# Graph attention over 8192 nodes: adjacency entries in transfers of two row tiles instead of one

**Profiler page.** One profiled execution on the slowest core, in us unless ns is written; L12 is line 12 of the kernel. 1 busy time (PEld: TensorE's weight loads), 2 busy tenths in 40 slices (PEclk: granted clock), 3 DMA queues, 4 the chain that ended last, 5 costly groups with the idle time before them and its releaser, 6 DMA issues.

```text
span 1247.2 us, 30657 instructions
## 1 busy us (share of the span) xinstructions
PE 1194.6 (96%) x11669; PEld 1172.8 (94%) x11669; DVE 1132.0 (91%) x1868; ACT 1136.8 (91%) x2012; POOL 301.3 (24%) x495
## 2 busy tenths in 40 slices
PE   7777999999999999999999999999999999999996
PEld 6667999999999999999999999999999999999996
DVE  8799999999999899999999899999999999999533
ACT  5896899999999899999999989999999999999995
POOL 3100013214141322314241422314231320413010
PEclk9987999999999999999999999999999999999998
DMA  9962879788979889898979889888989878896321
GB/s 231 186 141 52 152 153 168 142 167 156 181 137 173 156 152 174 152 174 156 164 140 181 162 144 165 156 175 150 166 158 169 162 143 172 153 170 127 52 44 26
DMA packets 198034, 186.55 MB, mean 150 GB/s; under 512 B 138432, under 2 KB 163072, under 8 KB 197888
## 3 DMA queue, kind: packets, MB, share of 16 engines
q0 software_dynamic: 44784, 138.17, 58.8%
q1 hardware_dynamic: 153104, 46.44, 21.1%
HBM read 281.02 MB, written 4.23 MB: 229 GB/s over the span
## 4 chain that ended last, share of the span: by engine, by line
PE 67%; issue 8%; ACT 8%; POOL 7%; DVE 5%; DMA 3%; SPq 0%; ACTq 0%; DVEq 0%; POOLq 0%
PE acc L959 56%; PE mb L944 11%; ACT mb L432 3%; ACT p_sb L445 2%; POOL s_sb L370 2%; POOL fs L381 2%; DMA s_sb<-in_adj_dram 1%; POOL fs L379 1%; POOL fs L382 1%; DMA mt<-sc 1%; DVE junk L644 1%; ACT ob L457 1%; POOL fs L380 1%; DVE sc L654 1%; DVE s_sb L546 1%
## 5 line engine op out<-in xcount | busy, mean ns | idle before, releaser
L959 PE MATMUL acc<-v,p_sb 128*128 128x129 f32 x8192 | 1027.4, 279 | 0.0
L959 PEld LDWEIGHTS acc<-v,p_sb 128*128 128x128 f32 x8192 | 956.5, 192 | 0.0
L644 DVE CUSTOM_DVE_ANT_0 junk<-s_sb,brow 128x2048 bf16<-128x2048 bf16 x248 | 565.5, 2280 | 0.0
L445 ACT ACTIVATE p_sb<-mb,pbias 128x512 f32<-128x512 f32 x640 | 430.1, 676 | 16.1 <-PE acc L959 11.8
L432 ACT ACTIVATE mb<-a8row,rbias 128x512 f32<-128x512 f32 x640 | 434.5, 679 | 0.0
L445 ACT ACTIVATE p_sb<-t_sb,bias 128x512 f32<-128x512 f32 x384 | 276.1, 719 | 63.0 <-DVE t_sb L717 41.5
L370 POOL DMA_DIRECT2D s_sb<-in_adj_dram x256 | 147.6, 600 | 673.0 <-PE mb L944 321.5
L944 PE MATMUL mb<-diag,s_sb 128*128 128x128 bf16 x3072 | 263.6, 220 | 19.2 <-DVE diag L701 9.1
L944 PEld LDWEIGHTS mb<-diag,s_sb 128*128 128x128 bf16 x3072 | 212.1, 98 | 36.8 <-ACT mb L432 19.6
L717 DVE SCALAR_TENSOR_TENSOR t_sb<-a8row,nb,mt 128x512 f32<-128x512 f32 x256 | 190.0, 744 | 1.2 <-ACT p_sb L445 1.2
L717 DVE SCALAR_TENSOR_TENSOR t_sb<-a8row,nb,mb 128x512 f32<-128x512 f32 x128 | 95.2, 744 | 61.1 <-PE mb L944 60.2
(11 more groups left out here) (121 smaller groups left out, 346.8 us busy)
## 6 DMA issues: line engine op xcount, KB each, us to landing
s_sb<-in_adj_dram POOLq DMA_DIRECT2D x256, 512.0 KB, 8.8
v<-in_x_dram SPq DMA_DIRECT2D x8, 512.0 KB, 7.2
a8row<-a_rows_dram SPq DMA_DIRECT2D x16, 256.0 KB, 3.8
ob<-in_x_dram POOLq DMA_DIRECT2D x15, 256.0 KB, 5.3
out_dram<-ob SPq DMA_DIRECT2D x15, 256.0 KB, 2.5
mt<-sc SPq DMA_TRANSPOSE x64, 4.7
xb<-in_x_dram SPq DMA_DIRECT2D x1, 256.0 KB, 3.7
out_dram<-ob SPq DMA_DIRECT2D x2, 128.0 KB, 1.8
```

The lines of the kernel that those rows point to most:

```text
L445: nc.scalar.activation(p_sb[:, g % 4, :], source, ACT.Exp, bias=offset).then_inc(exp_ok, 1)
L644: V.tensor_tensor_reduce(product, mask_at(item // R, r), brow[:, k * QW:(k + 1) * QW], 1.0, -1.0, ALU.mult, ALU.max, pm[:, r, k:k + 1]).th ...
L959: last = T.matmul(acc[:, c:c + DV], p_sb[:, g % 4, r * P:(r + 1) * P], v[:, col_of(g), :], start=(j == 0 and r % 2 == 0), stop=True, skip_ ...
```

**Timings so far.**

- time, median of 3 runs: 1251.63 us (1248.5 to 1253.15)
- the profiled execution: 1249.04 us, span 1247.2 us
- busy share: PE, DVE, ACT, POOL: 96%, 91%, 91%, 24%
- PE busy from 60 to 110 us: 33.05 of 50 us
- PE busy from 300 to 600 us: 297.43 of 300 us
- PE busy from 900 to 1100 us: 198.46 of 200 us
- share of the 16 transfer engines, 0 to 60 us: 0.98
- share of the 16 transfer engines, 300 to 600 us: 0.88

**Computes.**

```python
h = maximum(layernorm(x), 0)
x_tan = logmap0(h)                       # arctanh(norm) * h / norm
wh1, wh2 = x_tan @ a[:128], x_tan @ a[128:]
e = leaky_relu(wh1 + wh2.T, 0.2)
attention = softmax(where(adj > 0, e, -9e15), axis=1)
out = x + proj(expmap0(attention @ x_tan))
```

**Change tried.** A quarter's entries come in two transfers, each of two row tiles (2 x 128 rows of 2048 int32, 2 MB read, 1 MB written), and no longer in four of one row tile. There is one semaphore for each pair of row tiles, and whoever waits for a row tile waits for its pair. Nothing else differs.

```diff
-        adj_in = [sem(f"adj_in{i}") for i in range(QRING * R)]
+        adj_in = [sem(f"adj_in{i}") for i in range(QRING * R // 2)]
...
         def wait_entries(engine, item):
+
             q = item // R
-            engine.wait_ge(adj_in[item % (QRING * R)], 16 * (q // QRING + 1))
+            engine.wait_ge(adj_in[item // 2 % (QRING * R // 2)], 16 * (q // QRING + 1))
...
-                for r in range(R):
-                    G.dma_start(mask_at(q, r), adj[b * BLK + r * P:b * BLK + (r + 1) * P, k * QW:(k + 1) * QW]
-                                ).then_inc(adj_in[(q * R + r) % (QRING * R)], 16)
+                for r in range(0, R, 2):
+                    G.dma_start(mask_at(q, r, 2).rearrange("p (r c) -> p r c", c=QW),
+                                adj[b * BLK + r * P:b * BLK + (r + 2) * P, k * QW:(k + 1) * QW
+                                    ].rearrange("(r p) c -> p r c", p=P)
+                                ).then_inc(adj_in[(q * R + r) // 2 % (QRING * R // 2)], 16)
```

**Predicted.** The prediction took TensorE's masked products to set the pace from 140 to 1100 us, with TensorE busy over 99%. Its sum was 1251.6 + 2.5 (later start) - 0.3 (shorter issues) = 1253.8 us, range 1249.5 to 1259.

**Outcome.** The edit hardly moved the run time (-0.22%).

The changed kernel takes 1246.63 us (median of 19 runs, 1244.77 to 1249.33); the kernel before, run beside it, takes 1249.42 us. The ratio is 0.9978, interval 0.9971 to 0.9985: faster by 2.8 us or 0.22%. The forecast was 1253.8 us, slower by 2.2.

What follows compares the result with a forecast made beforehand.

Steps and rivals of the forecast that it cites:

- the preamble: At the start, ScalarE's first sign pass waits for row tiles 4 and 5 together: 2.5 us later, carried to the end.
- pairs as such are worth nothing in the loop: In the steady stretch make_mask waits for two row tiles anyway, so one transfer for both should move nothing.
- the term of -0.3 us for the shorter issues: On GpSimd a quarter's issues go from 2.4 to 1.9 us: worth nothing, or some tenths where VectorE awaits the root.
- The 1251.6 us that the forecast added to: Whole kernel before the change: the starting time, to which 2.5 us were added and from which 0.3 were taken.
- The named way to the other side: Pair lands by 28.3 us, ending 3.28 us of ScalarE idling; root waits lose 3 us: 1245 us. Over 0.5% faster: 0.1.

**Why the prediction was wrong.**

**The main cause.** Once a block, in 14 of the 16 blocks, VectorE waits for the root (a square root as a chain of 14 small operations on GpSimd), and the root stands in GpSimd's queue behind the issues of one load of entries, the time that GpSimd itself spends on starting these transfers. It starts when the issues are done (at 280.85 us in the third block, after issues that began at 278.75), though its input is there earlier: moved ahead of the load it started 22.7 to 22.9 us after the block's first sum and not 33.5 to 36.4. Two issues of 256 rows take 1.43 us where four of 128 rows took 2.12, so the root comes sooner and VectorE waits less. With pairs for that load alone, one quarter in four of the loop, the kernel took 1241.91 us against 1247.44 (5.5 us less), VectorE's wait for the root fell from 19.8 to 8.8 us and TensorE's wait for ScalarE from 5.7 to 0.6. With pairs for the other three quarters of the loop and not for that one it took 1248.32 us: no gain. The whole change gives only 2.8 us, since about 2.3 are lost in the preamble.

**Right: the preamble.** The forecast was that ScalarE's first sign pass, which makes the entries of row tile 4 alone into a mask, would start 2.5 us later and that the delay would be carried to the end. It started at 33.78 us instead of 31.57, 2.2 us later, and the first sum of a block came 2.3 us later. With single transfers for that one quarter of the preamble and pairs for all others the kernel took 1242.29 us, 5.15 under the kernel before, so the delay costs about 2.35 us at the end.

**Right: pairs as such are worth nothing in the loop.** Masks are made two row tiles at a time, so a transfer of both ends soon enough. The kernel with pairs everywhere in the loop but ahead of the root shows it: its ratio to the kernel before is 1.0006, with an interval of 0.9997 to 1.0014.

**Wrong: the term of -0.3 us for the shorter issues.** This is the step that turned the sign: the term measured some -5 us (-5.15 with the preamble's delay taken out). The 1251.6 us that the forecast added to, a median of 3 runs, was also 2.2 us above the 1249.42 of 19, which moves the number and not the sign. In the term two things were mis-sized:

- What it was multiplied with. The prediction put down "some tenths", because GpSimd is busy for only 24% of the span and TensorE for over 99% of the loop. But VectorE's wait for the root stood in the list of waits of before: 14 times, 19.8 us in all, 1.4 us a time. The issues' saving, some 0.7 us, comes off such a wait once in each of these blocks, and measured it is some 5 us over the run, more than the preamble's loss. It is not 14 times 0.7, because only a long wait costs: blocks with a wait of up to 0.65 us took 70.26 to 70.40 us, those with 2.03 us 71.27 to 71.54. Part of TensorE's last per cent in the loop was where these waits ended: from 300 to 600 us it had been busy for 297.43 us. The line of that stretch in the changed kernel (us from and to, length, then busy us of PE, PEld, DVE, ACT and POOL with their counts, then granted clock, transfer engines' share and GB/s):

```profile
300.00:600.00 300.00, 298.45 (x2990) 293.81 (x2990) 288.88 (x439) 283.60 (x499) 68.07 (x95) 1.00 0.88 161
```

- The issue itself. It was estimated at 0.95 us for 256 rows, on a line drawn through the add of x, which has 512 short rows. It measured 0.736 us on average against 0.600 for 128 rows: twice the rows for 0.14 us more. This is the smaller error: a quarter's issues were to save 0.5 us, and ahead of the root they saved 0.7.

**The named way to the other side.** The prediction named a way in which the change would win, with two halves: a pair that lands by 28.3 us, and 3 us from the root's waits. The first did not happen (the pair landed by 33.76), the second did, and was larger. It was given as the exception and was the rule.

**What stays open.** The pairs ahead of the root changed the issue and the transfer together; a kernel with the shorter issue alone wasn't tried. The traces speak for the issue: from 140 to 1180 us no engine but GpSimd waits for a transfer, before or with pairs for that load alone, and the transposing transfer lands after 4.7 and 4.6 us in the median. That the root's wait is the way by which the time moves is shown from the other side: with single transfers throughout and the root moved ahead of that load, the wait was gone and the kernel took 1243.33 us, 4.1 less. In its one profiled execution, the slowest, 5.3 us of new waits for entries stood in the list; whether they account for the difference to 5.5 us is not shown. The one profiled execution of the changed kernel still had 14.3 us of root waits, and that of the kernel with single transfers for the preamble's second quarter 10.4. In the former the load ahead of the root starts later in its block (32.5 us after the first sum in the median, against 32.0); why it does isn't settled.

**What to carry to other kernels.**

Read an in-order queue by what stands behind its long entries, not by the engine's busy share: an engine busy for 24% of the time delayed a loop that was bound by another at 99%. Where the list of waits shows the same short wait once in every round, price a change to anything queued ahead of its source by the number of rounds, and compare rounds with short and long waits first, as only the part above about 1 us cost anything here. And when transfers are merged, look for the one consumer that needed only the first half; here leaving that one quarter in single transfers is worth about 2.35 us, nearly as much as the 2.8 us that the whole change brought.

**What the hardware showed beside it.**

The root's small operations (128 x 4 elements) take 0.20 us each when they run freely, but some take 2.12. In the third block of the kernel before, GpSimd's L380 runs from 284.01 us for 2.12 us, while VectorE's row maximum, which reads two tensors, runs beside it:

```profile
283.79 2.28 DVE L644 CUSTOM_DVE_ANT_0 junk<-s_sb,brow 128x2048 bf16<-128x2048 bf16 x1
```

Both end within 0.1 us of each other (286.13 and 286.07). The Trainium skill, page "SBUF — State Buffer", section "Who interferes with whom", says that a VectorE instruction with two SBUF inputs contends with a GpSimd instruction that reads SBUF; this pair of rows agrees. A root of 14 operations of 0.2 us, 2.8 us of work, takes 9.9 us here (280.85 to 290.79). The last root of the run, with no row maximum beside it, takes 4.6 us (1187.97 to 1192.59).
